# Retention layers: group norm in channel-major layout, keys by values as diagonal 32x32 tiles, a new order of work on four engines

### What does this kernel compute?

```python
def _retention(x, Wq, Wk, Wv, Wg, Wo, gn_s, gn_b, Dm, cos, sin):
    Q = (x @ Wq).reshape(B, S, H, DH)
    K = (x @ Wk).reshape(B, S, H, DH)
    V = (x @ Wv).reshape(B, S, H, DH)
    Q = _rotate(Q, cos, sin)
    K = _rotate(K, cos, -sin)
    att = jnp.einsum('bnhd,bmhd->bhnm', Q, K) * Dm
    Y = jnp.einsum('bhnm,bmhd->bnhd', att, V)
    mu = Y.mean(-1, keepdims=True)
    var = Y.var(-1, keepdims=True)
    Y = (Y - mu) * jax.lax.rsqrt(var + EPS)
    Y = Y.reshape(B, S, D) * gn_s + gn_b
    G = jax.nn.swish(x @ Wg)
    return G * Y @ Wo
...
for i in range(L):
    Yr = _retention(_layer_norm(X, ln_scale, ln_bias), Wq[i], ...) + X
    X = jax.nn.gelu(_layer_norm(Yr, ln_scale, ln_bias) @ W1[i]) @ W2[i] + Yr
```

### What was edited?

The outputs stay channel-major. ScalarE squares them straight from PSUM; eight small matmuls per step (2 chunks by 4 quarters) against the block matrix give the variance per head and token; VectorE takes it with one small operation. The inverse roots are spread over the 16 channels by ScalarE, transposed by TensorE, and two VectorE operations scale, shift and gate. Two pairs of transposes become one, and ScalarE loses the copy to token-major and the scaling by the group norm's scale and bias. Keys by values, one 128x128 product per chunk before, are four 128x32 by 32 products per chunk, which hold only the diagonal blocks; a compact running sum of 128x32 is kept, and the masked 128x128 state is made from it. All four engines have a new order of stages, the same one for full and for last steps, and the projection is added in the next step of VectorE.

```diff
@@ ScalarE @@
+                def scales_spread(t, u, on):
+                    if on(5):
+                        wait(act, s["rs_ready"], t + 1)
+                        wait(act, s["scale_ready"], t - 5)
+                        act.activation(head_rs[:].rearrange("p c (a d) -> p (c a) d", d=DH),
+                                       spread(rs[:, 6:22].unsqueeze(2), 2, DH), ACT.Copy) \
+                           .then_inc(s["rs_spread"], 1)
-                def outputs_kept(t, u, on):
...
-                        act.activation(yc[:, v].rearrange("p a b -> p (a b)"), b_y[:, 0:256], ACT.Copy) \
...
-                def heads_scaled(t, u, on):
...
-                        act.activation(ynT[:], b_og[:, 0:256], ACT.Identity,
...
-                def squares(t, u, on):
...
-                        act.activation(sq[:], yc[:, v], ACT.Square, scale=DH ** -0.5).then_inc(s["sq_ready"], 1)
...
                 def outputs_copied(t, u, on):
-                    if on(2):
-                        g = t - 2
+                    if on(3):
+                        g, v = t - 3, (u - 3) % RING
+                        wait(act, s["yn_ready"], g - 3)
+                        wait(act, s["var_ready"], g)
                         wait(act, s["y_ready"], 2 * g + 2)
-                        wait(act, s["ytok_ready"], g)
-                        act.activation(yT[:].rearrange("p a b -> p (a b)"), b_y[:, 0:256], ACT.Copy) \
-                           .then_inc(s["yT_sb"], 1)
+                        act.activation(sqT[:].rearrange("p a b -> p (a b)"), b_y[:, 0:256], ACT.Square,
+                                       scale=DH ** -0.5)
+                        act.activation(yT[:, v], b_y[:, 0:256], ACT.Copy).then_inc(s["yT_sb"], 1)
...
+                    tables_doubled(t, u, on)
+                    scales_spread(t, u, on)
+                    values_copied(t, u, on)
+                    outputs_copied(t, u, on)
+                    rows(t, u, on)
+                    input_rows(t, u, on)
+                    mlp_rows(t, u, on)
+                    first_raw(t, u, on)
+                    rows_copied(t, u, on)
+                    qk_copied(t, u, on)
+                    second_raw(t, u, on)
+                    mlp_hidden(t, u, on)
+                    queries_by_head(t, u, on)
@@ TensorE @@
+                def states(t, u, on):
+                    if on(2):
+                        g, v = t - 2, (u - 2) % RING
+                        if on(5):
+                            wait(pe, s["yn_ready"], t - 4)
+                        else:
+                            wait(pe, s["yT_sb"], g)
+                        wait(pe, s["state_ready"], 2 * g + 1)
+                        for c in range(2):
+                            pe.matmul(b_y[:, c * P:c * P + P], state[:, c], qkT[:, v, 0, c], start=(c == 0),
+                                      stop=False, skip_group_check=True).then_inc(s["state_read"], 1)
+
+                def head_variances(t, u, on):
+                    if on(3):
+                        g = t - 3
+                        if not on(1):
+                            wait(pe, s["var_taken"], t - 3)
+                        wait(pe, s["yT_sb"], g + 1)
+                        for c in range(2):
+                            for q in range(4):
+                                ins = pe.matmul(head_var[32 * q:32 * q + 32, c * HEADS:c * HEADS + HEADS],
+                                                sqT[:, c, 32 * q:32 * q + 32], block[:, 0:P:DH],
+                                                start=True, stop=True)
+                        ins.then_inc(s["var_ready"], 1)
...
+                def scales_turned(t, u, on):
+                    if on(5):
+                        wait(pe, s["yT_sb"], min(t - 2, STEPS))
+                        wait(pe, s["rs_spread"], t - 4)
                         for c in range(2):
-                            ins = pe.transpose(b_og[:, c * P:c * P + P], yc[:, v, c], eye)
-                        ins.then_inc(s["gyt_ready"], 1)
+                            ins = pe.transpose(b_y[:, c * P:c * P + P], head_rs[:, c], eye)
+                        ins.then_inc(s["scale_ready"], 1)
...
                         for c in range(2):
-                            plain = ve[:, v, c].rearrange("p q e j d -> p q (e j) d")[:, :, 0:4:3, :]
-                            ins = pe.matmul(b_og[:, c * P:c * P + P], qk[:, v, c, 1], plain,
-                                            start=True, stop=True)
+                            for q in range(4):
+                                plain = ve[:, v, c, q].rearrange("p e j d -> p (e j) d")[:, 0:4:3, :]
+                                ins = pe.matmul(pair_kv[32 * q:32 * q + 32, c], qk[:, v, c, 1, 32 * q:32 * q + 32],
+                                                plain, start=True, stop=True)
                         ins.then_inc(s["kv_ready"], 1)
...
+                    scales_turned(t, u, on)
+                    mlp_down(t, u, on)
+                    rows_turned(t, u, on)
+                    project(t, u, on)
+                    qk_turned(t, u, on)
+                    states(t, u, on)
+                    mlp_up(t, u, on)
+                    queries_keys(t, u, on)
+                    values_gate(t, u, on)
+                    keys_by_values(t, u, on)
+                    head_variances(t, u, on)
+                    both_outputs(t, u, on)
+                    both_scores(t, u, on)
@@ VectorE @@
                 def keys_values(g, c):
+
+                    wait(dve, s["kv_taken"], 2 * g + c)
                     wait(dve, s["state_ready"], 2 * g + c - 1)
                     wait(dve, s["kv_ready"], g + 1)
-                    dve.scalar_tensor_tensor(out=kvm[:, c], in0=b_og[:, c * P:c * P + P],
-                                             scalar=chunk_decay(g, c), in1=block,
-                                             op0=ALU.mult, op1=ALU.mult).then_inc(s["kv_taken"], 1)
+                    dve.scalar_tensor_tensor(out=kv_sum[:, c], in0=kv_sum[:, 1 - c],
+                                             scalar=chunk_decay(g, c - 1), in1=pair_kv[:, c],
+                                             op0=ALU.mult, op1=ALU.add).then_inc(s["kv_taken"], 1)
...
+                    dve.scalar_tensor_tensor(out=state[:, 1 - c].rearrange("p (q n) -> p q n", q=4),
+                                             in0=spread(kv_sum[:, c].unsqueeze(1), 1, 4),
+                                             scalar=chunk_decay(g, c),
+                                             in1=block.rearrange("p (q n) -> p q n", q=4),
+                                             op0=ALU.mult, op1=ALU.mult).then_inc(s["state_ready"], 1)
...
-                def head_variances(t, u, on):
...
-                        dve.tensor_reduce(mv[:, 6:22, 1], sq[:].rearrange("p c (a d) -> p (c a) d", d=DH),
-                                          AX.X, ALU.add).then_inc(s["var_ready"], 1)
...
+                        dve.scalar_tensor_tensor(out=gyT[:].rearrange("p a b -> p (a b)"), in0=ynT[:],
+                                                 scalar=gn[:, 1, layer(g):layer(g) + 1], in1=gate[:, g % GROUPS],
+                                                 op0=ALU.add, op1=ALU.mult).then_inc(s["gy_ready"], 1)
...
-                        dve.tensor_tensor(yv, yv, spread(rs[:, 6:22].unsqueeze(2), 2, DH), ALU.mult) \
...
+                        dve.scalar_tensor_tensor(out=ynT[:], in0=b_y[:, 0:256],
+                                                 scalar=gn[:, 0, layer(g):layer(g) + 1], in1=yT[:, g % RING],
+                                                 op0=ALU.mult, op1=ALU.mult).then_inc(s["yn_ready"], 1)
...
+                def variances_taken(t, u, on):
+                    if on(5):
+                        wait(dve, s["var_ready"], t - 4)
+                        dve.tensor_scalar(vv[:, 6:22], head_var, EPS, None, ALU.add).then_inc(s["var_taken"], 1)
...
+                    row_statistics(t, u, on)
+                    projection_added(t, u, on)
+                    variances_taken(t, u, on)
+                    mlp_statistics(t, u, on)
+                    aggregated(t, u, on)
+                    newton = chain_begun(t, on)
+                    block_joined(t, u, on)
+                    chain_ended(t, newton)
+                    means(t, u, on)
+                    values_centred(t, u, on)
+                    cos_part(t, u, on)
+                    sin_part(t, u, on)
+                    first_keys_values(t, u, on)
+                    second_state(t, u, on)
+                    first_state(t, u, on)
+                    gated_values(t, u, on)
+                    second_keys_values(t, u, on)
+                    first_scores_masked(t, u, on)
+                    heads_normalised(t, u, on)
+                    gated(t, u, on)
+                    mlp_joined(t, u, on)
+                    second_scores_masked(t, u, on)
```

(83 more changed lines are left out.)

118 lines of the change are left out of this document (5 added, 113 removed).

### What does the profiler show before the change?

One profiled execution on the slowest core, in us unless ns is written; L12 is line 12 of the kernel. 1 busy time (PEld: TensorE's weight loads), 2 busy tenths in 40 slices (PEclk: granted clock), 3 DMA queues, 4 the chain that ended last, 5 costly groups with the idle time before them and its releaser, 6 DMA issues. The chain is left out here.

```text
span 588.1 us, 14041 instructions
## 1 busy us (share of the span) xinstructions
PE 528.0 (90%) x4404; PEld 414.8 (71%) x4404; DVE 493.4 (84%) x1816; ACT 362.9 (62%) x831; POOL 214.6 (36%) x224
## 2 busy tenths in 40 slices
PE   0788899999999999999989997996499999897994
PEld 0656788878888888888877564994255777456992
DVE  6799999999999999999887787788958999993663
ACT  2577887887887887887767494686143310122860
POOL 2343543534534534534540073573200000072761
PEclk9999999999999999999999899899699999998998
DMA  8969999993000000000000311323000000012315
GB/s 307 366 191 181 183 184 178 187 179 58 2 2 2 2 3 2 2 2 3 2 1 2 116 47 56 94 62 99 0 0 1 2 1 1 1 51 60 100 56 161
DMA packets 61129, 43.29 MB, mean 74 GB/s; under 512 B 4640, under 2 KB 58272, under 8 KB 60800
## 3 DMA queue, kind: packets, MB, share of 16 engines
q1 hardware_dynamic: 56160, 35.42, 30.0%
q0 software_dynamic: 2496, 5.13, 2.6%
q10 hardware_dynamic: 2400, 1.84, 1.0%
HBM read 18.38 MB, written 24.01 MB: 72 GB/s over the span
## 5 line engine op out<-in xcount | busy, mean ns | idle before, releaser
L550 POOL TENSOR_TENSOR qk<-cosq,sinq 128x512 f32<-128x512 f32 x32 | 44.0, 1376 | 166.1 <-DVE cosq L870 166.1
L530 POOL TENSOR_TENSOR att<-att,small 128x512 f32<-128x512 f32 x64 | 80.3, 1275 | 6.7 <-ACT att L360 6.7
L1234 POOL DMA_INDIRECT rows_back<-ffn_yt,ffn_front x46 | 47.1, 1024 | 41.2 <-DVE ffn_yt L1585 39.9
L368 ACT ACTIVATE xz<-resid,nmr,rs 128x128 f32<-128x128 f32 x128 | 53.0, 481 | 13.0 <-DVE nmr L932 12.9
L1414 PE MATMUL banks<-ffn_xtT,ffn_wt 128*128 128x128 f32 x368 | 51.4, 285 | 2.0 <-DVE ffn_hr L1579 1.9
L1414 PEld LDWEIGHTS banks<-ffn_xtT,ffn_wt 128*128 128x128 f32 x368 | 47.0, 200 | 2.9 <-ACT ffn_wt L1261 2.1
L820 DVE TENSOR_TENSOR att<-banks,small 128x512 f32<-128x512 f32 x64 | 43.9, 686 | 2.2 <-PE banks L589 1.0
L1086 PE MATMUL banks<-small 128*128 128x512 f32 (+1 forms) x74 | 31.7, 547 | 13.1 <-POOL osc_taps L1657 11.5
L1225 POOL DMA_INDIRECT rows_in<-ffn_front,ffn_slot x32 | 31.7, 989 | 29.7 <-DVE ffn_slot L1497 20.8
L1217 POOL MEMSET ffn_all_one<- 128x8 f32 x2 | 0.2, 105 | 106.2 <-POOLq L1649 83.8
L360 ACT ACTIVATE att<-banks 128x512 f32<-128x512 f32 x64 | 38.3, 603 | 0.2 <-PE banks L589 0.2
(11 more groups left out here) (260 smaller groups left out, 1446.9 us busy)
## 6 DMA issues: line engine op xcount, KB each, us to landing
rows_in<-zero_rows SPq DMA_DIRECT2D x16, 1032.0 KB, 18.9
shared_tab<-in_rot SPq DMA_DIRECT2D x3, 1024.0 KB, 12.7
routed_sb<-in_routed SPq DMA_DIRECT2D x1, 3072.0 KB, 11.9
ffn_front<-rows_in SPq DMA_DIRECT2D x46, 64.5 KB, 1.8
ffn_yg<-rows_back SPq DMA_DIRECT2D x8, 256.0 KB, 4.0
shared_tab<-in_rot ACTq DMA_DIRECT2D x1, 1024.0 KB, 10.0
w<-in_W SPq DMA_DIRECT2D x2, 512.0 KB, 7.3
times<-in_times SPq DMA_DIRECT2D x1, 1024.0 KB, 5.1
```

What stands on the lines that cost most here:

```text
L368: ins = act.activation(xz[:, n], resid[:, (g % GROUPS) * 2 + n % 2], ACT.Identity, scale=rs[:, n:n + 1], bias=nmr[:, n:n + 1])
L530: pool.tensor_tensor(att[:, c, HALF:HEADS], att[:, c, HALF:HEADS], spread(causal.unsqueeze(1), 1, HALF), ALU.mult) \
L550: pool.tensor_tensor(qk[:, v].rearrange("p a b c -> p (a b c)"), cosq[:].rearrange("p a b -> p (a b)"), sinq[:].rearrange("p a b -> p (a b ...
L1234: pool.indirect_dma_start(rows_back, bass.IndirectOffsetOnAxis(ap=token, axis=0), yt[:, j % RING], None).then_inc(stored[j % RING], 16)
```

### How long did it take before?

| | before |
|---|---|
| device time, median of 3 runs | 592.34 us |
| span of the profiled execution | 588.1 us |
| its instructions | 14041 |
| TensorE matmul (PE) busy | 528.0 us (90%) |
| TensorE weight load (PEld) busy | 414.8 us (71%) |
| VectorE (DVE) busy | 493.4 us (84%) |
| ScalarE (ACT) busy | 362.9 us (62%) |
| GpSimd (POOL) busy | 214.6 us (36%) |

### Faster or slower?

New time over old: 1.1196, so slower.

The changed kernel takes 662.09 us (median of 4 runs, 659.09 to 663.22) against 592.23 us before: 1.1196 times as long, with a 95% interval of 1.1156 to 1.1236. It is 70 us slower.

A forecast was written before the change was run, and what follows sets the result against it. VectorE was taken to set the pace at 9.0 us a step; afterwards VectorE would allow 8.7, TensorE 8.5, a TensorE-ScalarE loop about 8.8. At 8.8, 32 steps save 6 to 8 us: likeliest 585 us, between 576 and 597.

The forecast's parts named there:

- the strongest way to the other side: Retention steps: small records over 32 ns each, or 0.3 us extra loop waits; step 9.2 us, kernel 598 us; slower 0.25.
- 8.7 us a step for VectorE: Full retention steps: after the savings on its operations, VectorE alone would allow about 8.7 us a step.
- the new place of the inverse-root chain: VectorE, retention steps: the chain runs with nothing between its links, estimated to give back 0.1 to 0.15 us.
- VectorE set the step of 9.0 us: Full retention steps before the change: VectorE, busy 93.7 of 100 us, sets the pace at about 9.0 us a step.
- The gain of the new arithmetic: VectorE, each step: smaller reduction saves about 0.2 us, narrower products of keys by values another 0.2 to 0.25 us.
- The room of about 0.8 us a step that I gave TensorE: Before the change: TensorE's weight load, busy 82.8 of 100 us, has little to give, about 0.8 us a step.
- TensorE would need 0.2 to 0.3 us more a step: TensorE, each step: new small records cost up to 1 us against about 0.7 us removed; it then needs about 8.5 us.
- a loop through ScalarE's copies and rows: Retention steps: TensorE outputs, ScalarE squares, copies and normalises rows, TensorE goes on; about 8.8 us with hops between engines.
- the 6.3 us of TensorE's stages: Term of the loop: TensorE turns the rows and goes on to the next outputs, about 6.3 us.
- the last steps change little: Last steps of the retention layers: with one order for all steps, they change little.

### Why was the prediction wrong?

I forecast 585 us, between 576 and 597, and the kernel takes 662.09. The direction was wrong, and the strongest way to the other side that I named (small TensorE records that cost more than 32 ns each, or 0.3 us of waits in a loop through TensorE and ScalarE, 598 us) was not what happened.

**The main cause.** In the new order VectorE's operations that take all their inputs from SBUF run beside GpSimd's, and wait for them. The two operations that make the state take 867 ns each instead of 347, the six-column operation at the head of the inverse-root chain 1048 instead of about 170, gate times normalised output 738 where it takes 485 alone. What VectorE's operations take beside GpSimd over the shortest of their own line adds up to 73.7 us, against 4.4 us before, and the kernel lost 70 us. The usual step went from 8.83 to 10.80 us; each step from 87 to 340 us, less the waits in it, is 8.63 to 8.65 us. With GpSimd's three instructions of a step cut to 8 columns the changed kernel took 597.41 us and its step went from 10.80 to 8.68 us; the same cut in the kernel before gave nothing (ratio 1.0003, 0.9969 to 1.0036). In the changed kernel no idle time of another engine from 60 to 350 us is ended by GpSimd, so it is not GpSimd's results that came too late. The two runs and the trace together show the cause.

**The mechanism, as rows show it.** An operation begun 0.15 us after GpSimd's 1.27 us mask ended 0.03 us after it. Operations with one input in PSUM run beside GpSimd unharmed, the mask of scores (673 to 680 ns) and the scaling of the outputs (467 to 471 ns), and so do, in the kernel before, row statistics (273 to 285 ns). The Trainium skill, "SBUF — State Buffer", section "Who interferes with whom", states that VectorE's second SBUF port is GpSimd's own, that an instruction with two SBUF inputs contends with a GpSimd instruction that reads SBUF, that one in a two-port mode (it lists `tensor_scalar`) can contend too, and that the later one blocks whole. The trace agrees on which operations wait: two with two SBUF inputs and the short ones of the chain, at up to 1.1 us each; whether the six-column operation ran in a two-port mode no run here shows. On the order it agrees for the six-column operation, but at the state operation the starts do not tell: by the records it begins 6 ns ahead of GpSimd's rotation sum, and it is still the one that waits, until 0.15 us after the sum's end. The old kernel avoids these waits by its order: its two masks on GpSimd, back to back, lie beside VectorE's reads of PSUM and its statistics, and its state operation is 341 to 353 ns between 100 and 280 us.

**The step that failed.** The prediction added up 8.7 us a step for VectorE, and missed a term of 2.15 us: the waits at GpSimd, which it put at nothing without a reason. It took VectorE's durations from the rows of before and added and subtracted them, as if an operation kept its duration wherever it is put. I costed the new place of the inverse-root chain (nothing between its links, 0.1 to 0.15 us) and of ScalarE's copies, but never laid VectorE's new order beside GpSimd's three instructions, which by the profile of before take 1376 ns and twice 1275 ns of each step. GpSimd did not occur in it at all.

**Point by point.** That VectorE set the step of 9.0 us, and would allow 8.7 us after the change, was right but for size of the first: the usual step before is 8.83 us, and with GpSimd's instructions cut it is 8.68. The gain of the new arithmetic was thus only 0.15 us a step, not 0.2 to 0.3. The room of about 0.8 us a step that I gave TensorE does not follow from the row that I took it from: weight load idle for 17 of 100 us is about 1.5 us of a step. That TensorE would need 0.2 to 0.3 us more a step was wrong in sign: the 32 small records start within 0.28 us together, where I allowed up to 1 us, against about 0.7 us that left, and weight load is busy about 6.9 us a step with GpSimd's instructions cut (79.7 of 100 us) where it was 7.3 before (82.8 of 100). That a loop through ScalarE's copies and rows would hold the step at 8.8 us did not show: with GpSimd's instructions cut the step was 8.68 us. Of its terms, the 6.3 us of TensorE's stages stood on no row. That the last steps change little was wrong: from the start of the 31st step to the first operation of the FFN it was 60.1 us before, 76.1 after, and 68.7 with GpSimd's instructions cut. So 8.6 us of the 16 lost there come of something else than the waits at GpSimd. These windows show it, of before, after, and after with the cut, in this order:

```profile
267.50:327.60 60.10, 56.63 (x520) 45.64 (x513) 49.26 (x205) 44.01 (x108) 17.81 (x36) 1.00 0.01 2
```

```profile
325.40:401.50 76.10, 59.25 (x669) 47.03 (x668) 58.18 (x209) 41.57 (x105) 19.16 (x39) 0.96 0.01 2
```

```profile
265.80:334.50 68.70, 57.87 (x668) 47.08 (x666) 50.84 (x207) 41.92 (x104) 5.88 (x36) 0.95 0.01 2
```

VectorE's busy time is 49.3 and 50.8 us in the first and the third, so what is added there is idle time. TensorE's granted clock is 0.95 in the third and 1.00 in the first: 6.8 us of the third are at half clock, which can be a part of it. The old kernel had an order of its own for the last steps, and the new one runs them in the order of the full ones; that this is what costs the 8.6 us is an inference, as no run put the old order of the last steps back.

**The clock, which is no share of its own.** TensorE's granted clock fell to 0.50, its 1.2 GHz level, in seven stretches of 3.4 to 6.8 us between 55 us and the end of the full steps at 350; before the change there was none. Two windows of the changed kernel, at half and at full clock:

```profile
212.80:216.20 3.40, 3.40 (x14) 3.04 (x13) 3.20 (x14) 1.08 (x2) 1.26 (x1) 0.50 0.00 0
202.00:205.40 3.40, 3.40 (x23) 2.84 (x21) 3.20 (x14) 2.47 (x5) 1.27 (x1) 1.00 0.00 0
```

From 100 us on, a step with such a stretch in it takes 10.84 to 10.91 us instead of 10.80, and the step behind it 11.57 to 11.70. But what that next step is longer by is again a wait at GpSimd: gate times output takes 0.86 to 0.99 us over its shortest there, and less than 0.08 us over it in the others. Its row, with the long ones as the maximum:

```profile
L913 DVE SCALAR_TENSOR_TENSOR gyT<-ynT,gn,gate x17: 552/560/1472, 101.6 to 278.1; 128x256 f32<-128x256 f32 x17
```

So what these steps are longer by is within the 73.7 us of waits. That the slower stretch shifts the engines against each other and so brings the wait is an inference from its coming in five cases of five. What brings a stretch on stays open. TensorE's weight load was busy 65.6 of 100 us in the changed kernel against 82.8 before, but with the two raw copies on ScalarE put together it was busy 67.3 of 100, and there, as with only GpSimd's masks cut, no such stretch lies between 71 and 330 us.

### What carries over to other kernels?

Before an order is changed, lay VectorE's operations beside GpSimd's and mark those with all inputs in SBUF; put reads of PSUM and statistics beside GpSimd's work, and count any other as lasting until GpSimd's instruction ends. A short operation there pays as much as a long one, and a busy VectorE with fewer instructions in the same window is the sign of it. Moving one victim away may only hand the wait to the next (with the state operations moved away from GpSimd's instruction the kernel still took 660.06 us, against 662.09), so count the sum over a step, and what the last one left holds up.

### What did the runs show of the hardware that I had not expected?

- A wait at GpSimd is recorded as busy time of VectorE and not as idle: the six-column operation is 172 ns or up to 1260 ns long, with 0.6 us of idle time ahead of eighteen of them together. The share of busy time hid the loss; the count of instructions in the window (293 against 365) did not.
- One ScalarE copy moved ahead of two others, with nothing changed on VectorE, took 24 us from the kernel, by moving GpSimd's second mask out of the way of the chain.
- Sixteen quartered TensorE products of 32 or 8 columns start within 0.15 us, about 9 ns a record, against 32 ns for the records with 128 columns (32 of them from 205.89 to 206.92).
- GpSimd may be the one that waits, and there it costs little. In the kernel before, its rotation sum begins while VectorE scales the outputs with two inputs in SBUF (201.21 us against 201.05 to 201.47 in one step), and takes 1387 ns; in the changed kernel, where that operation is gone, it takes 1269 ns. That this difference is the wait is an inference. The rows are of before, then of the changed kernel:

```profile
L550 POOL TENSOR_TENSOR qk<-cosq,sinq x20: 1385/1387/1397, 103.8 to 271.9; 128x512 f32<-128x512 f32 x20
...
L521 POOL TENSOR_TENSOR qk<-cosq,sinq x16: 1265/1269/1275, 109.2 to 274.9; 128x512 f32<-128x512 f32 x16
```
